# A split first load, shifted table work and half residuals at the end of a convolution and LoRA-ffn kernel

## What was changed

The load of head 0's window becomes two loads, its first 128 columns with a semaphore of their own; one warm-up matmul moves from ahead of the first convolution to behind its block 0. VectorE makes the low part of head 1's window ahead of the first mask, and the fine angles of heads 8 to 15 behind that mask; their sine on ScalarE moves into step 1. GpSimd's table work for heads 16 to 31 moves one head later. In step 9, as in step 2, ScalarE makes the splits of the next head behind the softmax instead of ahead of it. At the end the residual of head 29 is made in two halves, one ahead of c_lo of head 31 and one behind it, and three ffn matmuls of head 30 (block 2 of bank 0) run ahead of bank 1 of head 31.

```diff
--- before.py
+++ after.py
@@ -24,7 +24,7 @@
 WIDE = L + E * R + E
 KB = HALF + E * R + E
 LORA_K = 3 * E * R + 2
-WARM_UP, EARLY = 2, 9
+WARM_UP, FILL, EARLY = 1, 1, 9
 FAR0 = 3
 KROW = P + L
 SCALING = 16.0 / 8.0
@@ -186,7 +186,8 @@
         k_done, k_ready = sem("k_done"), sem("k_ready")
         k_stored = [sem(f"k_stored{n}") for n in range(4)]
         coarse_ready, late_coarse_ready = sem("coarse_ready"), sem("late_coarse_ready")
-        first_block_hi, first_block_lo = sem("first_block_hi"), sem("first_block_lo")
+        first_block_loaded, first_block_hi, first_block_lo = (
+            sem("first_block_loaded"), sem("first_block_hi"), sem("first_block_lo"))
         pick_ready, picked, pick_used = sem("pick_ready"), sem("picked"), sem("pick_used")
         prior_ready, w_hi_ready, w_ready, mask_ready = (
             sem("prior_ready"), sem("w_hi_ready"), sem("w_ready"), sem("mask_ready"))
@@ -208,6 +209,7 @@
             sem("inv_ready"), sem("az_ready"), sem("z_hi_ready"), sem("z_lo_ready"))
         zt_done, zt_ready, lora_done, out_ready = (
             sem("zt_done"), sem("zt_ready"), sem("lora_done"), sem("out_ready"))
+        half_out = sem("half_out")
 
         block = ctx.enter_context(nc.Block())
 
@@ -274,7 +276,11 @@
 
             sp.wait_ge(zeros_stored, 16)
             sp.wait_ge(k_stored[0], 16)
-            load_t(0, 0)
+            row = kpad[0:1, :]
+            sp.dma_start(t_raw[:, 0, 0:P], bass.AP(row.tensor, row.offset + 1, [[1, P], [1, P]])).then_inc(
+                first_block_loaded, 16)
+            sp.dma_start(t_raw[:, 0, P:], bass.AP(row.tensor, row.offset + 1 + P, [[1, P], [1, L - P]])).then_inc(
+                t_loaded[0], 16)
             load_t(1, 1)
 
             def step(s, p, inner):
@@ -306,6 +312,8 @@
                             sp.dma_start(out[:, H - 1, cols], o_sb[:, q, cols]).then_inc(stored[q], 16)
                         return
                     sp.wait_ge(out_ready, s - 2)
+                    if not inner and s == H:
+                        sp.wait_ge(half_out, 1)
                     sp.dma_start(o_to, o_sb[:, q]).then_inc(stored[q], 16)
                     if here(s - 1, inner):
                         load_x(s - 1, q)
@@ -417,17 +425,17 @@
             def split(h, p, inner):
                 split_u(h, p)
                 split_t(h, p)
-                if not inner and h == 4:
+                if not inner and h == 5:
                     coarse_turns(slice(*BATCHES[2])).then_inc(pool_step, 1)
                     pool_done[0] += 1
-                if not inner and h == 5:
+                if not inner and h == 6:
                     pool.wait_ge(pool_step, pool_done[0])
                     coarse_offset(slice(*BATCHES[2])).then_inc(late_coarse_ready, 1)
-                if not inner and h == 6:
+                if not inner and h == 7:
                     pool_done[0] = decays(*BATCHES[2], pool_done[0], (1, 2, 4))
-                if not inner and h == 7:
+                if not inner and h == 8:
                     pool_done[0] = decays(*BATCHES[2], pool_done[0], (8,))
-                if not inner and h == 8:
+                if not inner and h == 9:
                     pool_done[0] = decays(*BATCHES[2], pool_done[0], (16,))
 
             steps(pool, split, 2, H)
@@ -481,14 +489,14 @@
             A.activation(lora_b[0:3 * E * R, :], pick_ps[0:3 * E * R, :], ACT.Copy, scale=SCALING).then_inc(lora_b_hi, 1)
             A.activation(lora_b[LORA_K - 2:LORA_K, :], b_raw[LORA_K - 2:LORA_K, :], ACT.Copy).then_inc(lora_b_hi, 1)
             coarse_angles(8, 15)
+            act.wait_ge(first_block_loaded, 16)
+            A.activation(t_hi[:, 0, 0:P], t_raw[:, 0, 0:P], ACT.Copy).then_inc(first_block_hi, 1)
             act.wait_ge(t_loaded[0], 16)
-            A.activation(t_hi[:, 0, 0:P], t_raw[:, 0, 0:P], ACT.Copy).then_inc(first_block_hi, 1)
             A.activation(t_hi[:, 0, P:], t_raw[:, 0, P:], ACT.Copy).then_inc(t_hi_ready, 1)
             act.wait_ge(picked, 3)
             A.activation(w_hi[:, :, L:], pick_a_ps, ACT.Copy).then_inc(w_hi_ready, 1)
             split_t(1, 1, 16)
             coarse_angles(15, 16)
-            fine_sines(1)
 
             def step(s, p, inner):
                 q = 1 - p
@@ -499,10 +507,11 @@
                     split_u(h, q, loads)
                     split_t(h, q, loads)
 
-                behind = not inner and s == 2
+                behind = not inner and s in (2, 9)
                 if not inner and s == 1:
                     act.wait_ge(conv_done, 1)
                     split_u(2, q, 32)
+                    fine_sines(1)
                 elif (inner or 2 <= h < H) and not behind:
                     split(h)
                 h = s - 2
@@ -760,13 +769,8 @@
             V.tensor_tensor(t_lo[:, 0, P:], t_raw[:, 0, P:], t_hi[:, 0, P:].bitcast(f32), ALU.subtract).then_inc(t_lo_ready, 1)
             dve.wait_ge(w_hi_ready, J + 1)
             V.tensor_tensor(w_lo[:, :, L:], pick_a_ps, w_hi[:, :, L:].bitcast(f32), ALU.subtract).then_inc(w_ready, 1)
-            t_f = did(fine_turns(late))
-            after(t_f)
-            t_f = did(fine_offset(late))
-            after(t_f)
-            t_f = did(fine_whole(late))
-            after(t_f)
-            fine_rest(late).then_inc(ang_ready, 1)
+            dve.wait_ge(t_hi_ready, 2)
+            V.tensor_tensor(t_lo[:, 1], t_raw[:, 1], t_hi[:, 1].bitcast(f32), ALU.subtract).then_inc(t_lo_ready, 1)
             table_step = [0]
 
             dve.wait_ge(mask_ready, 1)
@@ -788,6 +792,16 @@
                         return
                     V.tensor_tensor(o_sb[:, q].rearrange("p (a n) -> p a n", a=2), ffn_ps[:, q, :, 0:HALF],
                                     x_sb[:, q].rearrange("p (a n) -> p a n", a=2), ALU.add).then_inc(out_ready, 1)
+
+                def late_half(a):
+                    h = H - 3
+                    cols = slice(a * HALF, (a + 1) * HALF)
+                    if a:
+                        dve.wait_ge(lora_done, h + 1)
+                        dve.wait_ge(x_loaded[p], 16 * ((h - p) // 2 + 1))
+                        dve.wait_ge(stored[p], 16 * ((h - p) // 2))
+                    V.tensor_tensor(o_sb[:, p, cols], ffn_ps[:, p, a, 0:HALF], x_sb[:, p, cols],
+                                    ALU.add).then_inc(half_out if a else out_ready, 1)
 
                 last = not inner and s == H + 1
                 joined = inner or FAR0 <= s < H
@@ -837,8 +851,9 @@
                     V.tensor_tensor(conv_ps[:, p], conv_ps[:, p], mask[:, :, :].rearrange("p j b -> p (j b)"),
                                     ALU.mult).then_inc(c_ready, 1)
                     if not inner and s == 0:
-                        dve.wait_ge(t_hi_ready, 2)
-                        V.tensor_tensor(t_lo[:, 1], t_raw[:, 1], t_hi[:, 1].bitcast(f32), ALU.subtract).then_inc(t_lo_ready, 1)
+                        table_step[0] = did(fine_turns(late))
+                        after(table_step[0])
+                        table_step[0] = did(fine_offset(late))
                     if not inner and s == 1:
                         dve.wait_ge(coarse_ready, BATCHES[1][1])
                         table_step[0] = did(coarse_whole(late))
@@ -883,9 +898,16 @@
                         dve.wait_ge(sin_ready, 6)
                         coarse_side(third).then_inc(table_ready, 1)
                     if not inner and s == H - 1:
-                        residual(H - 3, p)
+                        late_half(1)
                     dve.wait_ge(c_hi_ready, s + 1)
                     V.tensor_tensor(c_lo[:, p], conv_ps[:, p], c_hi[:, p].bitcast(f32), ALU.subtract).then_inc(c_lo_ready, 1)
+                    if not inner and s == H - 1:
+                        late_half(0)
+                    if not inner and s == 0:
+                        after(table_step[0])
+                        table_step[0] = did(fine_whole(late))
+                        after(table_step[0])
+                        fine_rest(late).then_inc(ang_ready, 1)
 
             steps(dve, step, 0, H + 3)
 
@@ -945,6 +967,7 @@
                 part(t_hi, u_lo, 0, start=False, stop=False)
                 pe.wait_ge(first_block_lo, 1)
                 part(t_lo, u_hi, 0, start=False, stop=False)
+                warm_up(FILL)
                 pe.wait_ge(t_hi_ready, 1)
                 for d in range(1, J):
                     part(t_hi, u_hi, d, start=False, stop=False)
@@ -977,8 +1000,12 @@
                 if bank == 1:
                     pe.wait_ge(c_hi_ready, h + 1)
                     pe.wait_ge(c_lo_ready, h + 1)
-                    if inner or h >= 2:
+                    if not inner and h == H - 1:
+                        pe.wait_ge(half_out, 1)
+                    elif inner or h >= 2:
                         pe.wait_ge(out_ready, h - 1)
+                elif not inner and h == H - 1:
+                    pe.wait_ge(out_ready, h - 1)
```

(3 more changed lines are left out.)

## The program it belongs to

```python
kernel = _get_kernel(log_dt, C, log_A_real, A_imag, Lq)
y = irfft(rfft(u_m, n=2*Lq) * rfft(kernel, n=2*Lq), n=2*Lq)[..., :Lq]
y = (y + u_m * D[:, None]) * mask[:, None, :]
base = einsum('bth,oh->bto', y, W_base) + b_base
z = einsum('bth,erh->bter', y, lora_A[active])
contribs = einsum('bter,eor->bteo', z, lora_B[active]) * SCALING
alpha = softmax(log(prior + EPS) + logits, axis=-1)
out = x + base + einsum('bteo,bte->bto', contribs, alpha)
```

## Baseline

| what | value |
|---|---|
| time, median of 3 | 196.23 us (196.19 to 196.46) |
| profiled execution, its own time | 196.39 us |
| its span | 194.6 us |
| TensorE busy | 181.9 us (93%) |
| VectorE busy | 144.0 us (74%) |
| ScalarE busy | 100.4 us (52%) |
| GpSimd busy | 92.6 us (48%) |
| TensorE on the chain that ended last | 80% |
| granted clock | 1.0 of full speed |

### One profiled run, no edit

The page is one execution under the profiler, slowest core; times in us unless marked ns, Lnnn a source line. Parts: engine busy times, 40 slices in busy tenths (PEclk is TensorE's granted clock), DMA queues, the critical chain, the costliest instruction groups (busy, mean ns, idle before and its releaser), DMA issues.

```text
span 194.6 us, 4403 instructions
## 1 busy us (share of the span) xinstructions
PE 181.9 (93%) x1326; PEld 172.0 (88%) x1326; DVE 144.0 (74%) x441; ACT 100.4 (52%) x294; POOL 92.6 (48%) x102
## 2 busy tenths in 40 slices
PE   0489899999999999999999999999999999999993
PEld 0358799999999989999999999999999999999982
DVE  4999798888888589856677766667666666677753
ACT  2779576344556965444444455544545544444331
POOL 5548256667665345434555555544444444555000
PEclk9999999999999999999999999999999999999999
DMA  3932483729756557649666666666666666643333
GB/s 96 258 153 78 142 272 92 201 95 272 267 197 201 197 163 216 190 139 298 199 200 190 198 187 205 207 190 189 211 216 216 211 209 184 219 148 111 109 108 108
DMA packets 21017, 35.73 MB, mean 184 GB/s; under 512 B 3546, under 2 KB 4346, under 8 KB 20876
## 3 DMA queue, kind: packets, MB, share of 16 engines
q1 hardware_dynamic: 21004, 35.57, 58.7%
HBM read 27.09 MB, written 8.47 MB: 183 GB/s over the span
## 4 chain that ended last, share of the span: by engine, by line
PE 80%; DVE 9%; DMA 4%; ACT 3%; issue 2%; DVEq 0%; ACTq 0%; SPq 0%
PE ffn_ps L985 48%; PE conv_ps L971 24%; PE ffn_ps L1008 4%; PE zt_ps L999 2%; PE pick_ps L966 2%; DMA t_raw<-kpad 2%; DMA kpad<-k_sb 1%; DMA modes<-modes_in 1%; DVE ex_q L580 1%; ACT L459 1%; ACT c_hi L538 1%; DVE conv_ps L837 0%; DVE o_sb L789 0%; PE zt_ps L905 0%; DVE t_lo L841 0%
## 5 line engine op out<-in xcount | busy, mean ns | idle before, releaser
L985 PE MATMUL ffn_ps<-w_hi,c_hi 128*128 128x256 f32 (+1 forms) x256 | 78.4, 306 | 0.3 <-issue 0.3
L386 POOL TENSOR_TENSOR u_split<-u_raw,u_split 128x512 fp32r<-128x512 f32 x31 | 40.5, 1306 | 74.8 <-ACT u_split L450 74.7
L985 PE MATMUL ffn_ps<-w_hi,c_lo 128*128 128x256 f32 (+1 forms) x256 | 74.1, 289 | 0.0
L985 PE MATMUL ffn_ps<-w_lo,c_hi 128*128 128x256 f32 (+1 forms) x256 | 73.6, 288 | 0.0
L985 PEld LDWEIGHTS ffn_ps<-w_hi,c_hi 128*128 128x128 f32 x256 | 48.2, 188 | 0.8 <-issue 0.5
L985 PEld LDWEIGHTS ffn_ps<-w_lo,c_hi 128*128 128x128 f32 x256 | 48.4, 189 | 0.0
L985 PEld LDWEIGHTS ffn_ps<-w_hi,c_lo 128*128 128x128 f32 x256 | 48.1, 188 | 0.0
L888 DVE TENSOR_TENSOR c_lo<-conv_ps,c_hi 128x512 fp32r<-128x512 f32 x32 | 22.1, 691 | 24.9 <-ACT c_hi L538 24.6
L390 POOL TENSOR_TENSOR t_lo<-t_raw,t_hi 128x512 fp32r<-128x512 f32 x30 | 38.9, 1295 | 0.9 <-ACT t_hi L454 0.9
L971 PE MATMUL conv_ps<-u_split,t_hi 128*128 128x256 f32 (+3 forms) x190 | 38.2, 337 | 0.0
L971 PEld LDWEIGHTS conv_ps<-u_split,t_hi 128*128 128x128 f32 x190 | 31.0, 189 | 2.8
(11 more groups left out here) (142 smaller groups left out, 210.8 us busy)
## 6 DMA issues: line engine op xcount, KB each, us to landing
u_raw<-u_in SPq DMA_DIRECT2D x32, 256.0 KB, 3.4
t_raw<-kpad SPq DMA_DIRECT2D x32, 256.0 KB, 3.7
x_sb<-x_in SPq DMA_DIRECT2D x32, 256.0 KB, 3.2
out<-o_sb SPq DMA_DIRECT2D x31, 256.0 KB, 2.1
w_raw<-wt_in SPq DMA_DIRECT2D x1, 1024.0 KB, 7.0
lb<-lb_in SPq DMA_DIRECT2D x1, 256.0 KB
la<-la_in SPq DMA_DIRECT2D x1, 256.0 KB
out<-o_sb SPq DMA_DIRECT2D x2, 128.0 KB, 1.8
```

What stands on the lines that cost most here:

```text
L386: P_.tensor_tensor(u_lo[:, p], u_raw[:, p], u_hi[:, p].bitcast(f32), ALU.subtract).then_inc(u_lo_ready, 1)
L985: mm = nc.tensor.matmul(ffn_ps[:, p, bank, 0:cols.stop - cols.start], cc[:, p, j * P:(j + 1) * P], w[:, j, cols], start=(n == 0 and j == 0 ...
```

## Measured

The kernel needs nearly the same time, 0.13% less.

| | before | changed |
|---|---|---|
| time, median of 20 | 196.39 us | 196.17 us |
| ratio to before | | 0.9987 (95% interval 0.9981 to 0.9993) |
| span of the profiled execution | 194.6 us | 194.3 us |
| TensorE busy | 181.9 us (93%) | 181.9 us (94%) |
| VectorE busy | 144.0 us | 145.2 us |

The kernel became 0.13% faster, about 0.25 us by the ratio and 0.22 us by the medians, where 1.1 us were forecast.

The account below looks back on a forecast made before the run. TensorE, busy 93% of the span, was taken to bound the kernel almost everywhere, with gains only where it stands still. Terms 0.3 + 0.25 + 0.45 + 0.1 = 1.1 us gave 195.1 us, range 194.7 to 195.7.

Parts of the forecast that it names:

- The first block's load of its own: Start, head 0's window: a 64 KB piece lands early, so block 0's three matmuls overlap the remaining load; 0.3 us gained.
- head 1's low part moved ahead of the first mask: Start: making it before the mask and sine-angle work removes the 0.28 us before head 1's matmuls; counted as 0.25 us.
- The moved angle work: Start, VectorE: falls into its wait for ScalarE and beside 3.3 us of ffn matmuls; claimed free.
- The splits of head 10 behind the softmax: Middle: softmax chain, said to be head 6's, comes about 1.0 us earlier; 0.45 us of TensorE idling removed.
- The end: Head 31: three matmuls fill TensorE's 0.32 us idle before the ffn, then the router chain takes over; 0.1 us gained.
- The slow case of 196.8 us: Extra issue delays second piece and head 1's window 0.5 us each; head 10's convolution waits 1 us; chance of slower 0.04.

## Looking back

### Why the prediction of 195.1 us was wrong

It had the direction (0.87 for faster, by over 0.2%) but not the size: the kernel gained 0.22 to 0.25 us (ratio 0.9987), outside the range of 194.7 to 195.7 us. That is within the 0.2% to which it gave a chance of 0.09.

- **The first block's load of its own, and head 1's low part moved ahead of the first mask** were put at 0.3 + 0.25 us. The trace shows 0.51 us at the start of the ffn of head 0. This held.
- **The moved angle work was called free**, because VectorE waits for ScalarE there and TensorE has 3.3 us of ffn matmuls. This is the step that failed. Only the lengths of the rows were added up, and nothing was asked of GpSimd's row in the same stretch. The last angle operation landed in a GpSimd split (the subtraction that makes the low part of u or of the window) and took 1.39 us instead of 0.43. The mask of head 1, its copy, the split of head 2's window and the Exp table load followed late (28.29 us against 27.63, though all had started ahead), and so did the z rows of head 0 and the mask of head 2. Then the rotation of the sines met the next split at its very start: 1.55 us, where it had met it a little later before and taken 1.30, and where it takes 0.42 when it gets through first. The low part of head 2's convolution result and the residual behind it came later still, and the ffn of head 2 waited 0.22 us for VectorE. Together 0.76 us were lost between the ffn of head 0 and of head 2, which is more than the start had won.
- **The splits of head 10 behind the softmax** were put at 0.45 us. The trace shows 0.46 us. The softmax chain that they free is that of head 7 and not, as the prediction has it, of head 6; its rows are read rightly. What was missed stands one step later: two heads' splits now come close together on GpSimd, the last of them ran while VectorE had to write the z rows of head 8, these took 1.05 us (0.40 before), and the next transpose came late. 0.26 us went back.
- **The end** was put at 0.1 us and gave about that: the three matmuls fill the idle 0.32 us, and the router chain of head 31 sets the end in their place.
- **GpSimd's table work one head later** was given no value. The trace shows 0.16 us: before, the z rows of head 1 took 0.85 us beside it, now 0.19, and the transpose behind them no longer waits. No run shows this move alone.
- **The slow case of 196.8 us** does not follow from its own terms: a second piece later by 0.5 us and a wait of 1 us on top of 195.1 give 196.6. Neither came. Counted from the first store, ScalarE starts on the second piece 0.1 us earlier than before, head 1's window is split 0.2 us later, and the convolution of head 10 doesn't wait; its window's low part is ready 0.13 us ahead of the matmuls that read it.

The main cause of the small gain is that VectorE and GpSimd block each other. On TensorE the change won 1.2 us (0.51 at the start, 0.46 in step 9, 0.16 in step 3, about 0.1 at the end) and lost 1.02 us (0.76 and 0.26) at two places where a VectorE operation with two inputs in SBUF started in a GpSimd split. That the blocking is the cause is shown by runs. With one more wait, which holds GpSimd's split of head 2 until the angles are done, the kernel took 195.75 us (ratio 0.996) against 196.17. With one that holds the low part of head 11's window until the z rows are written, it took 195.98 us (0.9977); this interval overlaps that of the changed kernel, but its trace has the z rows at 0.19 us and the transpose 0.24 us earlier. With both it took 195.75 us (0.9952). With VectorE's order at the start put back and all else as changed it took 195.80 us (0.9963), although its ffn of head 0 starts 0.49 us later. None of this took work away from any engine. By the medians the runs recover up to 0.42 of the 1.02 us; in the profiles it is 0.31 to 0.71 us. The rival reading, that ScalarE's new order or the later load of head 1's window is the cost, is refuted: both stayed in these runs.

It could have been read before the change. In the trace of the kernel before, the z rows take 0.19 us alone, 0.85 for head 1 and 0.40 to 0.41 for heads 3 to 6, each time with a GpSimd operation under way at their start.

The Trainium skill states this rule in "SBUF — State Buffer", section "Who interferes with whom": a VectorE instruction with two SBUF inputs contends with a GpSimd instruction that reads SBUF, and the pair of ports that the two engines share is an exclusive lock. The traces agree: 0.43 us became 1.39 us and 0.19 us became 1.05 us, while operations with one input in PSUM kept their 0.7 us beside such splits.

Open stays how much of the remaining time the tie of the rotation and the split at 31.4 us costs from run to run. Two profiles with the same code up to there differ by 0.42 us at the convolution of head 4. With VectorE's order put back there is no tie, as GpSimd starts 0.26 us ahead, but no run lets VectorE go first for certain.

### What to carry to other kernels

Before small VectorE work is moved into a gap, look at GpSimd's row over the gap, and not only at the length of the gap: an operation that reads two SBUF tensors cost there what was left of the GpSimd operation, plus its own time less about 0.14 us. When GpSimd has slack, one wait can hold its long operation back behind VectorE's short one; here that was worth 0.42 us, and putting VectorE's order back 0.37, which these runs can't tell apart. And work that is moved behind something on one engine arrives late and bunched on the next one, so follow it for one step more than the step that gains.

### What the runs showed of the hardware

- How long VectorE is held can be worked out from the rows. In the six profiles 42 z rows operations (0.19 us alone) start inside a GpSimd operation in the first 80 us; each took what was left of it plus 0.19 us, less 0.13 to 0.15 us. The angle operation comes near it: 1.12 us were left, 0.43 is its own, and it took 1.39, which is 0.16 less than the sum.
- A VectorE tensor_scalar of 256 elements with one SBUF input, 0.28 us alone, took 1.06 us in the midst of a GpSimd split (from 26.06 us, the split from 25.68 to 26.97). So two tensor inputs are not needed. The Trainium skill, "SBUF — State Buffer", section "Who interferes with whom", lists tensor_scalar among the operations that can take the pair of ports that VectorE and GpSimd share.
- When both start within 0.02 us in the profile, either can be the one that stands still, and the order of their rows doesn't tell which. GpSimd's row is 0.02 us ahead in both of these runs, with the same order of work: VectorE 0.42 us and GpSimd 1.59 us in one, VectorE 1.57 us and GpSimd 1.31 us in the other.
